# Output sums as sixteen equal parts and the feature pipeline two steps on, in a feed-forward kernel on one core

**Profile.** How to read it: one execution, slowest core, us unless ns; L and a number is a source line. 1 busy time by engine, 2 the same in 40 slices (tenths; PEclk the granted TensorE clock), 3 DMA queues, 4 the chain that set the end, 5 groups by cost and what they waited for, 6 DMA issues and landing times. The chain is left out here.

```text
span 902.5 us, 19204 instructions
## 1 busy us (share of the span) xinstructions
PE 769.6 (85%) x7152; PEld 513.1 (57%) x7152; DVE 538.8 (60%) x1025; ACT 368.2 (41%) x632; POOL 440.3 (49%) x616
## 2 busy tenths in 40 slices
PE   5686999999999998984666988979879888897986
PEld 3564668776877685762232654636435555563455
DVE  6562753685377545654556667676667676863453
ACT  3321333232323232323445545555445555554541
POOL 4399459545944692032343444434444443543442
PEclk9797799999999998997796999999989999898999
DMA  8246147314741664058224063251622534315122
GB/s 304 105 156 193 66 152 266 122 46 163 245 131 35 196 214 99 2 189 285 84 87 148 6 202 123 91 191 49 198 85 86 188 103 154 128 59 200 48 72 72
DMA packets 64313, 120.54 MB, mean 134 GB/s; under 512 B 12144, under 2 KB 28656, under 8 KB 62192
## 3 DMA queue, kind: packets, MB, share of 16 engines
q1 hardware_dynamic: 64240, 119.53, 40.6%
HBM read 82.94 MB, written 36.57 MB: 132 GB/s over the span
## 5 line engine op out<-in xcount | busy, mean ns | idle before, releaser
L1194 POOL TENSOR_TENSOR act<-inter,act 128x512 f16<-128x512 f32 x128 | 152.5, 1194 | 87.6 <-ACT act L1234 87.4
L1304 DVE SCALAR_TENSOR_TENSOR inter<-ubank,c_up,gated 128x512 f32<-128x512 f32 x128 | 96.0, 750 | 99.3 <-ACT gated L1238 81.9
L1238 ACT ACTIVATE gated<-gbank,c_gate 128x512 f32<-128x512 f32 x128 | 88.0, 687 | 59.2 <-PE gbank L1401 58.9
L1441 PE MATMUL ybank<-down,act 128*128 128x160 f16 x512 | 110.7, 236 | 0.0
L1442 PE MATMUL ybank<-down,act 128*128 128x160 f16 x512 | 109.8, 235 | 0.0
L1443 PE MATMUL ybank<-down,act 128*128 128x160 f16 x512 | 109.7, 235 | 0.0
L1234 ACT CAST act<-inter 128x512 f16<-128x512 f32 x128 | 78.7, 615 | 43.8 <-DVE inter L1304 43.5
L1401 PE MATMUL gbank<-z,s_twice 128*32 128x512 f16 x512 | 53.7, 409 | 44.8 <-DMA z<-token_features 22.9
L897 POOL TENSOR_TENSOR hr<-hmv,heps 128x1 f32<-128x1 f32 x32 | 6.1, 192 | 162.4 <-DVE hmv L926 162.4
L1441 PEld LDWEIGHTS ybank<-down,act 128*128 128x128 f16 x512 | 50.4, 98 | 37.1 <-issue 36.6
L1401 PE MATMUL ubank<-z,s_twice 128*32 128x512 f16 x512 | 53.2, 406 | 19.9 <-DVE inter L1304 19.7
(11 more groups left out here) (190 smaller groups left out, 2178.0 us busy)
## 6 DMA issues: line engine op xcount, KB each, us to landing
x_ln<-x SPq DMA_DIRECT2D x64, 256.0 KB, 3.7
z<-token_features SPq DMA_DIRECT2D x16, 1024.0 KB, 6.6
job<-job_in SPq DMA_DIRECT2D x24, 640.0 KB, 5.4
shared<-x SPq DMA_DIRECT2D x32, 256.0 KB, 2.7
x<-shared SPq DMA_DIRECT2D x32, 256.0 KB, 2.0
token_features<-z_hi SPq DMA_DIRECT2D x64, 128.0 KB
token_features<-z_lo SPq DMA_DIRECT2D x64, 128.0 KB
x_res<-x SPq DMA_DIRECT2D x32, 256.0 KB, 2.7
```

The source lines that it names most:

```text
L1194: pool.tensor_tensor(hidden[par][:, i, TOK:2 * TOK], inter[:, i % INTERS, :], hidden[par][:, i, 0:TOK], ALU.subtract).then_inc(inter_ready, 1)
L1238: act.activation(gated[:, slot % 2, :], gbank[:], ACT.Silu, scale=c_gate[:]).then_inc(silu_done, 1)
L1304: dve.scalar_tensor_tensor(out=inter[:, i % INTERS, :], in0=ubank[:], scalar=c_up[:], in1=gated[:, i % 2, :], op0=ALU.mult, op1=ALU.mult). ...
L1441: pe.matmul(out, hidden[par][:, r, high], box[:, 0], start=False, stop=False)
```

**Old kernel.**

| | before |
|---|---|
| median of 3 runs | 900.88 us (900.14 to 902.31) |
| the profiled execution's own time | 904.34 us |
| its span | 902.5 us |
| TensorE busy | 769.6 us (85%) |
| VectorE busy | 538.8 us (60%) |
| GpSimd busy | 440.3 us (49%) |
| ScalarE busy | 368.2 us (41%) |
| mean granted TensorE clock | 0.934 |

**Task.**

```python
x = x + _layernorm(_L0_attn_ref(_layernorm(x, axis=-1), ...), axis=-1)
x = x + _layernorm(_L0_ffn_ref(_layernorm(x, axis=-1), gate_cp, up_cp, down_cp), axis=-1)
# _L0_ffn_ref, weights rebuilt by Catmull-Rom splines from control points:
gate = jnp.einsum('bsh,ih->bsi', hidden_states, gate_w)      # 512 -> 2048
up = jnp.einsum('bsh,ih->bsi', hidden_states, up_w)
inter = jax.nn.silu(gate) * up
return jnp.einsum('bsi,hi->bsh', inter, down_w)              # 2048 -> 512
```

**Patch.** Step i of group g now computes part i of group g-1. A part is four rows of boxes of one tile of tokens; the first part of a tile also starts the sum with moment bank 0, and the last part ends it with moment bank 1. The semaphore for the moments counts each bank. The evacuation of an output tile stands in steps 4, 8, 12 and 0. In the feature pipeline statistics run for the tile after the one in hand, in step 1 of four; normalisation, h_hi and h_lo are in step 0, transposes in step 1, copy and products in step 2, and z_hi and z_lo in step 3. Loads of tokens are one tile further ahead.

```diff
...
     PER = I // d_dram.shape[0]
-    WINDOWS = ((), range(0, 5), range(5, 10), range(10, I))
-    WON = [14 if r < 5 else 15 if r < 10 else 16 for r in range(I)]
-    PARTS_AT = [(), (), (0,), (1,), (2,), (3, 4), (5,), (6,), (7,), (8,), (9,), (10,), (11, 12), (13,), (14,), (15,)]
-    EVAC_AT = {6: 0, 9: 1, 13: 2, 17: 3}
+    EVAC_AT = {4: 0, 8: 1, 12: 2, 16: 3}
     x1_t = x1.rearrange("(n p) e -> n p e", p=P)
...
-            def group(g, par, count, evac_z, prep, stream):
+            def group(g, par, count, made, begun, more):
                 for j in range(Q):
-                    quad(g, par, count, j, j < evac_z, j < prep, j < stream)
-
-            group(0, 0, 1, Q, Q, Q)
-            group(1, 1, 1, Q, Q, Q)
+                    quad(g, par, count, j, j < made, j < begun, more)
+
+            group(0, 0, 1, Q, Q, True)
+            group(1, 1, 1, Q, Q, True)
             with engine.Fori(0, GROUPS // 2 - 2) as pair:
                 for par in range(2):
-                    group(2 * pair + (2 + par), par, pair + 2, Q, Q, Q)
-            group(GROUPS - 2, 0, GROUPS // 2, 3, 2, 1)
-            group(GROUPS - 1, 1, GROUPS // 2, 0, 0, 0)
+                    group(2 * pair + (2 + par), par, pair + 2, Q, Q, True)
+            group(GROUPS - 2, 0, GROUPS // 2, 2, 1, False)
+            group(GROUPS - 1, 1, GROUPS // 2, 0, 0, False)
...
-            def quad(g, par, count, j, evac_z, prep, stream):
-                if stream:
-                    m = g * Q + j + AHEAD + 1
+            def quad(g, par, count, j, made, begun, more):
+                if more:
+                    m = g * Q + j + AHEAD + 2
                     sp.wait_ge(feats.h_normed, m - RING + 1)
-                    feats.load(sp, x1_t, m, (j + AHEAD + 1) % RING)
-                if evac_z and j == 2:
+                    feats.load(sp, x1_t, m, (j + AHEAD + 2) % RING)
+                if j == 2 and not (isinstance(g, int) and g == GROUPS - 1):
                     regroup(g + 1, 1 - par, count)
...
+            feats.load(sp, x1_t, Q + 3, 3)
             for q in range(Q):
...
-            def quad(g, par, count, j, evac_z, prep, stream):
+            def quad(g, par, count, j, made, begun, more):
                 for s in range(4):
...
                         o_scale(before, q)
-                    if s == 0 and prep:
-                        feats.scale(pool, g * Q + j + AHEAD)
+                    if s == 1 and begun:
+                        feats.scale(pool, g * Q + j + AHEAD + 1)
...
             low(0, 0, 0)
+            feats.scale(pool, Q + 2)
             schedule(pool, quad)
...
                 act.wait_ge(inter_done, n + 1)
-                act.wait_ge(part_done, g * PARTS + WON[i])
+                act.wait_ge(part_done, g * PARTS + (13 + i // 4))
                 act.copy(hidden[par][:, i, 0:TOK], inter[:, i % INTERS, :]).then_inc(inter_hi_done, 1)
...
                 act.wait_ge(mom_done, g * 2 + (bank + 1))
-                act.wait_ge(part_done, g * PARTS + (PARTS + 13))
+                act.wait_ge(part_done, g * PARTS + (PARTS + (13, 16)[bank]))
                 act.activation(mom_hi[:, bank, :], mbank[bank][:], ACT.Copy, scale=MOMENT_SCALE).then_inc(mom_hi_done, 1)
...
-            def quad(g, par, count, j, evac_z, prep, stream):
+            def quad(g, par, count, j, made, begun, more):
                 for s in range(4):
...
                         moment_hi(g, 0)
-                    if s == 0 and evac_z:
-                        feats.z_high(act, g * Q + j + AHEAD - 1, (j + 1) % Q, g + 2, z_banks)
-                    if s == 1 and prep:
+                    if s == 0 and made:
                         feats.high(act, g * Q + j + AHEAD)
+                    if s == 3 and made:
+                        feats.z_high(act, g * Q + j + AHEAD, (j + 2) % Q, g + 2, z_banks)
...
             silu_at(1, 1)
+            feats.z_high(act, Q + 1, 1, 1, z_banks)
             schedule(act, quad)
...
                 dve.wait_ge(mom_hi_done, g * 2 + (bank + 1))
-                low = dve.scalar_tensor_tensor(out=mom_lo[:, bank, :], in0=mbank[bank][:], scalar=MOMENT_SCALE,
-                                               in1=mom_hi[:, bank, :], op0=ALU.mult, op1=ALU.subtract)
-                if bank == 1:
-                    low.then_inc(mom_ready, 1)
+                dve.scalar_tensor_tensor(out=mom_lo[:, bank, :], in0=mbank[bank][:], scalar=MOMENT_SCALE,
+                                         in1=mom_hi[:, bank, :], op0=ALU.mult, op1=ALU.subtract).then_inc(mom_ready, 1)
...
-            def quad(g, par, count, j, evac_z, prep, stream):
-                m, slot = g * Q + j + AHEAD, (j + AHEAD) % RING
-                loads = g + (1 + (j + AHEAD) // RING)
+            def quad(g, par, count, j, made, begun, more):
+                m = g * Q + j + AHEAD
+                loads = g + (1 + (j + AHEAD + 1) // RING)
                 for s in range(4):
                     n = g * I + i
-                    if s == 3 and prep:
+                    if s == 2 and made:
                         feats.turn_copy(dve, m, z_banks)
                         product(n + 2, i + 2)
-                    if s == 0 and evac_z:
-                        feats.z_low(dve, m - 1, (j + 1) % Q, z_banks)
                     if i == 0 and not (isinstance(g, int) and g == 0):
...
                         o_finish(before, q)
-                    if s == 0 and prep:
-                        feats.stats(dve, m, slot, loads)
-                    if s == 1 and prep:
-                        feats.norm(dve, m, slot)
+                    if s == 0 and made:
+                        feats.norm(dve, m, (j + AHEAD) % RING)
                         feats.low(dve, m)
+                    if s == 1 and begun:
+                        feats.stats(dve, m + 1, (j + AHEAD + 1) % RING, loads)
+                    if s == 3 and made:
+                        feats.z_low(dve, m, (j + 2) % Q, z_banks)
...
             feats.turn_copy(dve, Q + 1, z_banks)
+            feats.stats(dve, Q + 2, 2, 2)
+            feats.z_low(dve, Q + 1, 1, z_banks)
             schedule(dve, quad)
...
                 if p < 2 and not (isinstance(g, int) and g == 0):
-                    pe.wait_ge(mom_ready, g)
+                    pe.wait_ge(mom_ready, g * 2 + p - 1)
                 bank = mbank[p % 2]
...
-            def moment_part(g, q):
+            def moment_rows(g, q, bank):
...
                 if q == 0:
-                    pe.wait_ge(mom_ready, g + 1)
-                pe.wait_ge((y_act, y_dve)[q % 2], held(pe, g * 2 + (q // 2 + 1)))
-                tokens = slice(q * P, (q + 1) * P)
-                for bank in range(2):
-                    pe.matmul(ybank[q % 2][:], mom_hi[:, bank, tokens], w_mom[:, bank, 0, :], start=bank == 0, stop=False)
-                    pe.matmul(ybank[q % 2][:], mom_hi[:, bank, tokens], w_mom[:, bank, 1, :], start=False, stop=False)
-                    mm = pe.matmul(ybank[q % 2][:], mom_lo[:, bank, tokens], w_mom[:, bank, 0, :], start=False, stop=False)
-                mm.then_inc(part_done, 1)
-
-            def box_part(q, rows, par):
+                    pe.wait_ge(mom_ready, g * 2 + (bank + 1))
+                if bank == 0:
+                    pe.wait_ge((y_act, y_dve)[q % 2], held(pe, g * 2 + (q // 2 + 1)))
+                tokens, sums = slice(q * P, (q + 1) * P), ybank[q % 2][:]
+                pe.matmul(sums, mom_hi[:, bank, tokens], w_mom[:, bank, 0, :], start=bank == 0, stop=False)
+                pe.matmul(sums, mom_hi[:, bank, tokens], w_mom[:, bank, 1, :], start=False, stop=False)
+                return pe.matmul(sums, mom_lo[:, bank, tokens], w_mom[:, bank, 0, :], start=False, stop=bank == 1)
+
+            def boxes_of(q, rows, par):
...
                     pe.matmul(out, hidden[par][:, r, high], box[:, 1], start=False, stop=False)
-                    mm = pe.matmul(out, hidden[par][:, r, low], box[:, 0], start=False, stop=r == I - 1)
+                    mm = pe.matmul(out, hidden[par][:, r, low], box[:, 0], start=False, stop=False)
+                return mm
+
+            def part(g, number, par):
+                q, n = number // 4, number % 4
+                if n == 0:
+                    moment_rows(g, q, 0)
+                mm = boxes_of(q, range(4 * n, 4 * n + 4), par)
+                if n == 3:
+                    mm = moment_rows(g, q, 1)
                 mm.then_inc(part_done, 1)
-            def part(g, number, par):
-                if number % 4 == 0:
-                    moment_part(g, number // 4)
-                else:
-                    box_part(number // 4, WINDOWS[number % 4], par)
-
-            def quad(g, par, count, j, evac_z, prep, stream):
+            def quad(g, par, count, j, made, begun, more):
                 m = g * Q + j + AHEAD
...
                     if not first:
-                        for number in PARTS_AT[i]:
-                            part(g - 1, number, 1 - par)
```

(5 more changed lines are left out.)

**Estimate beforehand.** The prediction took TensorE as the engine with least slack in the feed-forward stretch, its arithmetic unchanged and only idle time movable. Terms 14 + 2 - 3.5 gave about 12.5 us less than 900.9: 888 us, range 872 to 902.

**Effect.** Change in run time: -2.8%.

| | before | after |
|---|---|---|
| median | 901.48 us (900.14 to 902.31, 4 runs) | 876.43 us (871.22 to 878.51, 4 runs) |
| ratio to before | | 0.9715, 95% interval 0.9668 to 0.9762 |
| span of the profiled execution | 902.5 us | 876.6 us |
| TensorE busy, idle | 769.6, 132.9 us | 764.5, 112.1 us |
| mean granted clock | 0.934 | 0.931 |

Idle time is span less busy time. It explains 20.8 of the 25.9 us between the spans; the other 5.1 us are busy time of the same matmuls. The mean clock of the whole program hardly differs, but by groups of tokens it does: 0.83 before and 0.74 after in the first group, 0.94 and 0.93 in groups 2 to 6, 0.93 and 0.99 in the seventh. A ratio comes with its interval and can differ from the quotient of the two medians by up to 0.2 points (here the quotient is 0.972).

What follows compares the result with a forecast made beforehand.

Steps and rivals of the forecast that it cites:

- The empty steps: Steps 0 and 1, idle without output sums: 60% of TensorE's 23.3 us waiting for product and SiLU recovered, 14 us.
- The crowded step 0: VectorE's moment remainder, output evacuation and normalisation in one step 0, h_hi before a SiLU: 0.5 us lost in each of seven groups, 3.5 us.
- The spill: TensorE's z waits of 16.7 us at the spill: no net gain, the wait moves from z to gated.
- The tail: Sums begin with moment bank 0 while bank 1 is evacuated: hides about 2 of 2.4 us waited for mom_lo.

**Why the prediction was right, and where it was not.**

**The main cause.** The change made the kernel 25 us faster (901.48 to 876.43 us, ratio 0.9715) because two halves work together, and neither has the gain alone. TensorE's idle time fell by 20.8 us (span less busy time). Output sums in every step give TensorE work in steps 0 and 1, where it used to run into VectorE's queue and wait for the product; the new order of the feature pipeline has the normalised tile ready when the transposes come. New sums alone: 0.996 of the time before. New feature pipeline alone: 0.989. Both: 0.9715. In the finished kernel, taking the sums out of steps 0 and 1 cost 1.5 points, some 14 us; putting the z evacuation back into step 0, ahead of the normalised tile's high and low halves (h_hi, h_lo), cost all of the gain (1.0023).

**Direction and size.** I forecast 888 us, 12.5 us faster, in a range of 872 to 902. The direction was right and the time lies in the range, but the gain was twice the forecast: one term was too small, one had the wrong sign, and one that I put at nothing cost 8 us.

**The empty steps.** I expected 60% of the 23.3 us of waits for product and SiLU back, 14 us, by work in steps 0 and 1 and by the z evacuations leaving step 0. The place was right and the term too small: between 480 us and the last groups the waits for the product went from 15.4 to 0.2 us and those for the SiLU in step 2 from 7.9 to 0.4, together 22.7 us. What I missed is that the work alone would not do it. With the new sums alone the product's waits were still 8.9 us, and those of the transposes for h_lo rose from 6.7 to 17.5 us; five steady groups took 287.5 us instead of 288.6.

**The crowded step 0.** I charged 3.5 us, because normalisation, a moment remainder and an output evacuation meet in VectorE's step 0. This step failed, with its sign: waits for h_lo fell over the whole block, from 12.6 to 7.6 us. I had counted what came into the step and not what left it. The z evacuations left it: with them put back there, TensorE waited 21.0 us for h_lo in steps 1, 5 and 9, and 3.5 in the change. The statistics left it too: with new sums, running them and GpSimd's scale a tile ahead took the kernel from 0.996 to 0.979 of the time before. And the normalisation had the wrong price. I took 1162 ns from the trace before; after the change each took 0.54 us. Before, 26 of 27 lay over GpSimd's subtraction of the low half and ended about 0.28 us after it; after, none overlaps it. What this alone is worth was not tested.

**The spill.** I said that it would bring nothing, and that the wait would move from z to the SiLU. The wait moved, but the stop grew: TensorE stood 16.7 us at it before (all for z) and 24.7 after (21.2 for the SiLU, 3.5 for z), ScalarE 22.7 and 31.4 us in the same five groups. From the first transfer issued to the release the spill took 14.7 to 15.9 us before and 14.4 to 15.8 after, so the time won in the steps that run meanwhile is partly waited out at its end.

**The seventh group.** Missed. It took 49.1 us instead of 57.8. Of the 8.7 us, 5.2 are idle time and 3.5 are busy time at a higher mean clock (0.99 instead of 0.93). No evacuation waits for the spill there, so its z a step earlier counts: the gate's wait for it fell from 5.77 to 3.53 us. Another 2.65 us of waits for SiLU and product in its step 2 are gone. With the new sums alone this group kept its 57.9 us, with the new pipeline alone it took 55.5.

**The tail.** I expected 2 of the 2.4 us waited for the moment remainder; 1.9 came (0.5 are left). The last group and the tail as a whole gained 4.9 us, since parts in its light steps help too; the new sums alone give this gain (64.9 us against 70.1). Yet the split of the moment banks, on which I rested that term, is not needed: with both banks first 0.5 us were left too, and the kernel was as fast (ratio 0.9716).

**The clock.** The mean granted clock was 0.934 before and 0.931 after, and my sum had no term for it. By groups it moved both ways: 0.83 and 0.74 in the first group, 0.93 and 0.99 in the seventh. Inside a group, step 2 of the second, after 1.6 us of idle time in steps 0 and 1 and 1.2 in the step itself, ran at a mean of 0.72 of 2.4 GHz, part of it at 1.2 GHz, and the same step after the change at 1.00. But the longer stop at the spill is followed by slow stretches after the change too. The Trainium skill, "TensorE: Matmul & The Clock Gate", section "What's actually happening", says that the throttled state is the default and that activity lifts it; by that rule, the slow step behind the idle one agrees.

**Open.** Normalisation, transposes and products a step earlier were not tried with the old statistics, nor the z evacuations in step 0 behind h_hi and h_lo, so the parts of the feature pipeline are priced only along the one path above. The stop at the spill was not removed in any run, and why the first group's clock is lower after the change was not looked into.

The Trainium skill, "Perfetto Trace Analysis", section "Optimization Strategy", advises to find the gaps of the limiting engine and make what they wait for start sooner or end faster. The runs agree, and they show that the gap that closes may open the next one: with the new sums alone the waits for the product fell from 15.4 to 8.9 us and those for h_lo rose from 6.7 to 17.5.

**What to carry to other kernels.**

When a schedule is dealt out anew, write for each wait what work the waiting engine has ahead of it and what the other engines have in their queues ahead of the releaser, before and after: what leaves a step counts as much as what enters. Filling a gap pays only if the next dependent instruction finds its operand ready, so price two coupled moves together and try each alone. In each queue, work that nobody needs soon belongs behind what the busiest engine needs next, as the z evacuations in step 0 show. A price taken from the old trace holds only while the same neighbours run beside the instruction: look what overlapped it. And where a transfer of fixed length ends a stretch, time won inside the stretch is partly waited out at its end.

**What was not expected.**

- Four moves that belong to one change gave ratios of 0.996, 0.979, 1.002 and 0.9715 when added one after the other; a search that keeps only moves that help would have stopped at the second.
- Waits trade places without a change in time: with both moment banks first, 8.5 us of waits for mom_lo came, h_lo's went from 3.5 to 0.7, and the kernel was as fast.
- Less idle time did not raise the mean clock of the program (112.1 us instead of 132.9, and 0.931 instead of 0.934), though it rose in the seventh group (0.99 instead of 0.93).
- VectorE's normalisation took 1.20 us on average while it lay over a subtraction on GpSimd, and 0.54 us without.
